# Two short awaited GpSimd writes in front of each scatter of tokens to slots

**Trace summary.** The page is one execution under the profiler, slowest core; times in us unless marked ns, Lnnn a source line. Parts: engine busy times, 40 slices in busy tenths (PEclk is TensorE's granted clock), DMA queues, the critical chain, the costliest instruction groups (busy, mean ns, idle before and its releaser), DMA issues.

```text
span 2587.7 us, 50085 instructions
## 1 busy us (share of the span) xinstructions
PE 2267.4 (88%) x19857; PEld 1219.7 (47%) x19922; DVE 1653.5 (64%) x3651; ACT 1443.8 (56%) x2121; POOL 659.1 (25%) x597
## 2 busy tenths in 40 slices
PE   5478898889889999999998999999979988998987
PEld 2011232123122323344535644577757776777886
DVE  7988878898888430445415455765758675757555
ACT  1067767776778789976696544344433434344422
POOL 2400010002001010312213431333253535315553
PEclk8589999999999999999999989899989989999989
DMA  4600100101101102121122331344444545434666
GB/s 152 213 29 14 51 14 15 51 14 45 50 12 41 29 19 68 41 68 38 50 59 53 71 103 31 96 141 142 139 138 124 158 139 160 137 113 146 201 207 188
DMA packets 156721, 230.46 MB, mean 89 GB/s; under 512 B 20033, under 2 KB 79937, under 8 KB 156233
## 3 DMA queue, kind: packets, MB, share of 16 engines
q1 hardware_dynamic: 141480, 202.84, 27.3%
q0 software_dynamic: 9984, 20.73, 2.5%
q10 hardware_dynamic: 5024, 3.67, 0.5%
HBM read 152.32 MB, written 75.40 MB: 88 GB/s over the span
## 4 chain that ended last, share of the span: by engine, by line
PE 37%; DVE 7%; DMA 6%; ACT 4%; POOL 4%; issue 4%; SPq 1%; DVEq 0%; POOLq 0%; ACTq 0%
PE PS L1163 7%; PE PS L1114 6%; PE PS L1068 6%; PE PS L1097 4%; PE PS L1180 4%; ACT PT L1270 3%; PE PS L959 2%; PE PS L1079 1%; DMA scr_o<-SG,TO 1%; PE PS L988 1%; PE PS L998 1%; POOL scr_y L1722 1%; DMA KO<-scr_k_sink 1%; PE PS L1124 1%; DMA WB<-in_mW 1%
## 5 line engine op out<-in xcount | busy, mean ns | idle before, releaser
L1270 ACT ACTIVATE PT<-PS 128x1024 f32<-128x1024 f32 (+5 forms) x1216 | 1028.3, 906 | 485.2 <-PE PS L1097 479.5
L1499 DVE TENSOR_REDUCE MS<-PS 128x2 f32<-128x1024 f32 (+3 forms) x736 | 784.8, 1099 | 230.4 <-PE PS L1079 227.5
L1114 PE MATMUL PS<-PT,VA 128*9 128x512 f32 (+10 forms) x6720 | 566.7, 439 | 9.5 <-ACT PT L1270 9.1
L1097 PE MATMUL PS<-QO,KO 51*128 51x512 bf16 (+12 forms) x3360 | 436.0, 305 | 40.0 <-DVE MS L1499 19.8
L1079 PE MATMUL PS<-KO,QO 48*128 48x512 bf16 (+3 forms) x1984 | 299.6, 328 | 108.3 <-DVE MS L1499 83.3
L1068 PE MATMUL PS<-c_half 128*128 128x128 bf16 (+5 forms) x1407 | 305.3, 296 | 56.1 <-DMA KO<-scr_k_sink 17.8
L1079 PEld LDWEIGHTS PS<-KO,QO 48*128 48x128 bf16 (+1 forms) x1984 | 110.2, 96 | 430.3 <-DVE MS L1499 231.1
L1163 PE MATMUL PS<-SG,WB 128*128 128x128 f32 x2208 | 288.8, 284 | 17.9 <-DMA WB<-in_mW 9.0
L1097 PEld LDWEIGHTS PS<-QO,KO 51*128 51x128 bf16 (+4 forms) x3360 | 149.5, 94 | 308.6 <-issue 108.9
L1163 PEld LDWEIGHTS PS<-SG,WB 128*128 128x128 f32 x2208 | 269.4, 198 | 29.1 <-issue 16.5
L1730 POOL DMA_INDIRECT scr_o<-SG,TO x184 | 179.8, 977 | 382.7 <-ACT SG L1304 354.3
(11 more groups left out here) (164 smaller groups left out, 2251.8 us busy)
## 6 DMA issues: line engine op xcount, KB each, us to landing
WB<-in_mW SPq DMA_DIRECT2D x184, 384.0 KB, 3.7
PT<-scr_y SPq DMA_DIRECT2D x40, 264.0 KB, 4.3
PT<-scr_o SPq DMA_DIRECT2D x16, 512.0 KB, 4.9
KO<-scr_k_full SPq DMA_DIRECT2D x32, 204.0 KB
QO<-scr_q_full SPq DMA_DIRECT2D x32, 192.0 KB
scr_q_causal<-PQ SPq DMA_DIRECT2D x24, 256.0 KB
QO<-scr_q_causal SPq DMA_DIRECT2D x32, 192.0 KB
scr_q_local<-PQ SPq DMA_DIRECT2D x24, 256.0 KB
```

The costliest lines, as they stand in the source:

```text
L1097: p = mm(pb[0:kn, h2, at:at + tn], k[:, k0:k0 + kn], q[:, t0:t0 + tn], start=not masked, stop=True, skip_group_check=masked)
L1114: p = mm(bank[32 * h:32 * h + D + 1, c0:c0 + tn], va[0:kn, :], pt[0:kn, h % 2, at:at + tn], start=s["first"] and j == 0, stop=s["last"] an ...
L1270: e = activation(pt[0:r, :, a:b], ps[0:r, :, a:b], ACT.Exp, scale=s["A"].scale)
L1499: v.tensor_reduce(to, got, AX.X, ALU.max).then_inc(S["top"], 1)
```

**Starting point.**

| | before |
|---|---|
| median of three runs | 2582.28 us |
| the profiled execution's own time, its span | 2589.47 us, 2587.7 us |
| TensorE busy | 2267.4 us (88%) |
| VectorE, ScalarE busy | 1653.5 us (64%), 1443.8 us (56%) |
| GpSimd busy | 659.1 us (25%) in 597 instructions |
| scatters, line 1722 | 128, 123.8 us busy |
| returns, line 1730 | 184, 179.8 us busy |

**Computes.**

```python
def _L1_ffn_ref(x, gate_w, rms_w, W1, W2, W3):   # E = 8 experts, K = 2 per token
    y = _rmsnorm(x, rms_w)
    vals, idx = jax.lax.top_k(jnp.einsum('bsd,ed->bse', y, gate_w), K)
    w = jax.nn.softmax(vals, axis=-1)
    w_full = jnp.einsum('bsk,bske->bse', w, jax.nn.one_hot(idx, E, dtype=x.dtype))
    up = jnp.einsum('bsd,end->bsen', y, W1)
    gate = jnp.einsum('bsd,end->bsen', y, W2)
    h = jax.nn.silu(up) * gate
    out = jnp.einsum('bsen,emn->bsem', h, W3)
    return x + jnp.einsum('bsem,bse->bsm', out, w_full)
...
x = L0_attn_a_x
...
x = x + _L1_ffn_ref(_layernorm(x), ...)      # experts, first
x = x + _L1_attn_b_ref(_layernorm(x), ...)   # the sink attention
x = x + _L1_ffn_ref(_layernorm(x), ...)      # experts, second
```

**Change tried.** In front of each of the 128 scatters GpSimd writes zeros into a new tile of 128 x 32 values that nothing reads, twice, and waits after each write until it has finished. The tile takes 128 bytes of each partition. The fixed order of the other steps is unchanged.

```diff
         MBD, BE2 = sb("MBD", [128, 128]), HOT[0:8, :, :].rearrange("p c n -> p (c n)")
+        PAUSE = sb("PAUSE", [128, 32])
...
             def scatter(s):
+                nonlocal seq
                 b, i = s["b"], s["i"]
                 w.wait_all(s.needs["zero"])
                 w.wait_all(s.needs["slots"])
                 w.wait_all(s.needs["y"])
                 for c in range(2):
+                    for _ in range(2):
+                        p.memset(PAUSE[:, :], 0.0).then_inc(S["pool_seq"], 1)
+                        seq += 1
+                        w.wait_ge("pool_seq", seq)
                     p.indirect_dma_start(scr_y[b], bass.IndirectOffsetOnAxis(ap=SL[b][:, c, i:i + 1], axis=0), XN[:, i, 0:ROW], None).then_inc(
                         S[s.signals["dma"].name], 16)
```

**Effect.** Change in run time: +1.3%.

| | before | after |
|---|---|---|
| median | 2582.73 us (10 runs, 2576.97 to 2596.13) | 2617.27 us (8 runs, 2607.47 to 2625.03) |
| ratio | | 1.0126, 95% interval 1.0104 to 1.0149 |
| profiled execution, its span | 2589.47 us, 2587.7 us | 2611.29 us, 2609.4 us |
| GpSimd busy, instructions | 659.1 us, 597 | 693.3 us, 853 |
| TensorE busy | 2267.4 us | 2269.8 us |

By the medians the kernel became 34.5 us slower (2617.27 - 2582.73); the ratio of the table, which is not simply that of the two medians, makes it 1.26%, or 32.5 us. Single executions lie up to 13 us off their median, so that two profiled ones may differ from the medians: these two are 21.8 us apart.

A forecast was written before the change was run, and what follows sets the result against it. Where the change acts, GpSimd's queue was taken to decide often, with TensorE 88% busy. Scatters on the chain (15 us) and the last returns (7.2 us), together 22.5 us, less 4.5 us, gave 2600 us, range 2589 to 2614 us.

The forecast's parts named there:

- No queue of transfers that spacing would relieve: Before the scatters: GpSimd's idle 0.30 us each is its own issue, so looser spacing relieves no queue of transfers.
- Two writes and waits cost 0.45 us a scatter: On GpSimd: two pairs cost 0.37 to 0.55 us, taken as 0.45 us; 7.2 us a batch's sixteen, 58 us in all.
- About 34 scatters lie on the path, and sixteen more in the last block; the rest cost little: Last 947 us: 34 scatters on the chain cost 15 us; last batch's second mixture delays returns 7.2 us; others cost little.
- TensorE fills part of the earlier delays with other batches' work, 4.5 us off: On TensorE, 88% busy: other batches' work fills part of the earlier delays, and some gaps were slack; 4.5 us taken off.
- The last block's returns come later by the full time of the writes: Last batch's second mixture: another batch's returns, for which ScalarE waits to free SG, come 7.2 us later; little other work left.
- The way to the other side, all early delays hidden, 2584 us: TensorE's interleaved work hides all earlier delays, last mixture's weights and rows wait anyway; some 2 us remain, 2584 us.

**Why the prediction was right and where it was wrong.**

The direction was right, the size was not: 2600 us with a range of 2589 to 2614 us was forecast, 18 us more than before, and 2617.27 us was measured, 34.5 us more. The 128 scatters come in eight blocks of sixteen, one for each batch and mixture. The main cause of the measured time is that the writes and their waits lengthen GpSimd's fixed queue by 0.30 us a scatter, 38.4 us in all, and that a delay of about nine tenths of that size reaches the end of the kernel, since what stands behind the scatters (the norm that needs XN, the returns that free SG) holds up VectorE, ScalarE and then TensorE. The number that shows it: with the same GpSimd time in one lump in front of each block of sixteen, and the scatters at their old pace, the kernel took 2620.11 us, as much as the change, beside 2583.17 us. The new tile without any write took 2583.98 us, and VectorE and ScalarE were busy as long after the change as before (1653.0 and 1443.5 us, before 1653.5 and 1443.8 us), so neither the layout nor slower work on those engines is the cause.

- **No queue of transfers that spacing would relieve.** Right. The kernel with the writes in one lump in front of each block, and so with the old spacing, was no slower and no faster than the change beyond the intervals (1.0151, 1.0122 to 1.0179, against 1.0126, 1.0104 to 1.0149).
- **Two writes and waits cost 0.45 us a scatter.** Too high. In a row of 26 such writes each takes 0.18 us with its wait, 0.13 of write and 0.05 of wait where the forecast had 0.08, so that two would be 0.36 us. The gap in front of the scatter is 0.28 us where it was 0.30 us, so the last wait is hidden in it: 1.57 us instead of 1.27 us from one scatter to the next, 0.30 us.
- **About 34 scatters lie on the path, and sixteen more in the last block; the rest cost little.** This is the step that failed. The 34 were read off the chain of waits of one execution, which names one path of several that were almost as long: in the profiled execution of the kernel with the unused tile and no write, some 66 scatters lay on it. Delay a little more, and further paths take over: after the change it was some 109, 106 us of the chain. With the writes in the first five blocks alone the kernel took 14.5 us more (9.6 to 21.4), with those in the last three alone 21.5 us more (11.9 to 25.6); that a late scatter costs more than an early one rests on the traces, as an equal share for each (21.6 and 12.9 us) lies at the ends of these intervals. By the forecast's own count and the measured price the sum would have been 50 x 0.30 = 15 us, less than half of the outcome, and 25 us with 66 in place of 34; the price that was too high hid part of the miss.
- **TensorE fills part of the earlier delays with other batches' work, 4.5 us off.** Of the first five blocks' 24 us about 9.5 us were indeed given back. For the last three blocks it was wrong and of the wrong sign: nothing was given back, and the longer wait of TensorE behind the seventh block (4.10 us, from 0.81) was followed by half its clock, some 4 us on top. With the writes in that one block alone, 4.8 us of GpSimd time, the kernel took 7.5 us more (3.6 to 11.4), and its trace shows the 4.09 us wait and the half clock behind it.
- **The last block's returns come later by the full time of the writes.** Right in kind, with 4 us for the forecast's 7.2 (against the trace with the unused tile alone its first scatter is 23.6 us late and its last 27.6 us).
- **The way to the other side, all early delays hidden, 2584 us.** It didn't come about: even with writes in front of sixteen of the 128 scatters alone the kernel took 2590.01 us, ratio 1.0029 (1.0014 to 1.0044).

What stays open: the traces of the changed kernel and of the one with the tile alone differ by 27 us, the medians by 33 us (2617.27 - 2583.98). The rest isn't placed; single executions of one kernel differ by as much. Nor is it shown how much of the 34.5 us the half clock costs: some 4 us is read from single traces, and the times of the runs do not tell it from the queue's delay.

**What to carry to other kernels.**

In a kernel whose engines run interleaved work in fixed orders, a delay on a lightly used engine is not paid by its share of the chain of waits alone: that chain shows one of several paths of nearly the same length, and two profiled executions with no write in them put 34 and 66 of the 128 scatters on it. So start from the whole added time (38.4 us here, of which 34.5 us was paid; in one block of sixteen alone 4.8 us cost 7.5 us) and ask for each stretch who stands behind it in the same queue and which single buffer or ring it frees. An idle share of 75% (GpSimd here) says nothing about bursts: sixteen scatters and the twelve returns behind them of the last batch filled the engine for 35 us in the kernel before, with only the 0.30 us of issue between them. Where a delay lengthens a wait of TensorE, look at the granted clock behind that wait before the sum is closed.

**What the runs showed of the hardware that was not expected.**

The gap in front of GpSimd's indirect DMA hides a wait: after an awaited write it was 0.28 us, and after another indirect DMA, with no wait at all, 0.30 us, though a wait between two writes took 0.05 us (0.18 less 0.13). So the first write with its wait cost 0.12 us and the second 0.18 us.

The fall of the clock went with the length of the same wait, TensorE's behind the seventh block of scatters: after 0.81, 0.87, 0.95 and 1.77 us TensorE stayed at full clock, after 4.09, 4.10, 4.35 and 4.48 us it ran at half for ten to twelve us of work, and came back. A wait of 4.52 us at another place, with the unused tile alone, was followed by a granted clock of 0.51 for five us.

Executions of one and the same kernel spread by about 0.7% (2607.47 to 2625.03 us for the changed one), and the mean granted clock goes along with it: 0.946 in the fastest, 0.934 in the slowest.
